# The edge stage of a four-layer graph network in another order: pair sums and node chunks later on each engine, gathers waited for one by one, batch norm inside the last transposition

### What does this kernel compute?

```python
def _L3_gnn_ref(x, edge_index, edge_attr, W1, b1, W2, b2, gamma, beta):
    src, dst = (edge_index[0], edge_index[1])
    msg = jax.nn.relu(x[src] + edge_attr)
    agg = jax.ops.segment_sum(msg, dst, num_segments=x.shape[0])
    h = x + agg
    h = jax.nn.relu(h @ W1 + b1) @ W2 + b2
    h = x + h
    mean = h.mean(axis=0)
    var = h.var(axis=0)
    return (h - mean) * jax.lax.rsqrt(var + BN_EPS) * gamma + beta
...
x = _layernorm(x + _L3_gnn_ref(x, edge_index, edge_attr_512, ...), axis=-1)
```

### Which lines change?

Each engine's loop of the edge stage runs over 51 steps (NG + LATE) in place of 42, and the parts of a step come in another order. TensorE scatters group g before it turns the pair of g - 2 and g - 1; ScalarE rectifies g before it copies that pair out; VectorE adds a pair's windows two steps later than before. A chunk's two matmul steps start three steps later (at_chunk), and its second half and its sums are spread over two steps each; the sixth chunk's second half and the whole seventh now stand in the steps behind the 42nd. Each of a group's four gathers has a semaphore of its own and is waited for by its own addition, and each addition frees its quarter of the slot. Batch norm no longer rewrites hT: its four scales and shifts are computed once for all four feature blocks, laid out as diagonal matrices, and the last transposition becomes, for each 128x128 block, a matmul of ones with the shift's diagonal plus one of hT with the scale's.

```diff
@@ -54,12 +54,12 @@
 HOTS = 4
 XRING = 3
 NPAIR = NG // 2
+LATE = 9
 CSTEP = 180
 NODE_CUTS = [0] + [CSTEP * (i + 1) - 24 for i in range(6)] + [N]
 NCUT = len(NODE_CUTS) - 1
 CGROUPS = NG // NCUT
 CMAX = max(b - a for a, b in zip(NODE_CUTS, NODE_CUTS[1:]))
-HALF = N // 2
 XTILES = 4
 TLAG = 3
 EPS = 1e-5
@@ -207,7 +207,7 @@
 
         lo_col = sb("lo_col", [P, HOTS, TPG], F32)
         hot_w = at("hot_w", [P, RING, TPG, EW], F32, w11_at)
-        assert w11_at + RING * TPG * EW * 4 <= w2_at
+        assert RING * TPG * EW <= 3 * D and w11_at + 4 * D * 4 <= w2_at
 
         zn = at("zn", [P, 2, D], F32, w2_at)
         h1 = at("h1", [P, KC, CMAX], F32, w2_at + 2 * D * 4)
@@ -220,6 +220,9 @@
         eps_s = sb("eps_s", [P, 1], F32)
         one_s = sb("one_s", [P, 1], F32)
         hot_abs = sb("hot_abs", [P, 2, P], BF16)
+        scale_d = at("scale_d", [P, KC, P], F32, w11_at)
+        shift_d = at("shift_d", [P, KC, P], F32, w11_at + D * 4)
+        ones_s = at("ones_s", [P, P], F32, w11_at + 3 * D * 4)
         stats = sb("stats", [P, 2, 6], F32)
         mv = sb("mv", [P, 2, 2], F32)
         std = sb("std", [P, 2], F32)
@@ -269,7 +272,7 @@
         x3_copied = sem("x3_copied")
         pre_done, h1_ready, h2_done = sem("pre_done"), sem("h1_ready"), sem("h2_done")
         ea_loaded = [sem(f"ea_loaded{i}") for i in range(RING)]
-        xg_loaded = [sem(f"xg_loaded{i}") for i in range(XRING)]
+        xg_loaded = [[sem(f"xg_loaded{i}_{r}") for r in range(TPG)] for i in range(XRING)]
         idx_seen = sem("idx_seen")
         add_done, relu_done, win_ready = sem("add_done"), sem("relu_done"), sem("win_ready")
         scat_done, zn_ready, turn_done, win_added = sem("scat_done"), sem("zn_ready"), sem("turn_done"), sem("win_added")
...
@@ -296,6 +299,13 @@
         def ea_rows(g):
 
             return edge_attr[g * GE:(g + 1) * GE, :].rearrange("(b p r) d -> p b (r d)", b=NB, r=2)
+
+        def at_chunk(q):
+
+            return CGROUPS * q + CGROUPS + 3
+
+        def halves(i):
+            return 2 * i, 2 * i + 1
 
         def chunk_ready(q):
 
@@ -458,11 +468,11 @@
 
             def gather(g):
                 slot = g % XRING
-                if g >= XRING:
-                    pool.wait_ge(add_done, g - XRING + 1)
                 for r in range(TPG):
+                    if g >= XRING:
+                        pool.wait_ge(add_done, TPG * (g - XRING) + r + 1)
                     pool.indirect_dma_start(out=xg[:, slot, r, :], out_offset=None, in_=x3_dram[:, :],
-                                            in_offset=bass.IndirectOffsetOnAxis(ap=srcT_i[:, r, g:g + 1], axis=0)).then_inc(xg_loaded[slot], 16)
+                                            in_offset=bass.IndirectOffsetOnAxis(ap=srcT_i[:, r, g:g + 1], axis=0)).then_inc(xg_loaded[slot][r], 16)
 
             for g in range(NG):
                 gather(g)
@@ -615,7 +625,7 @@
             act.copy(hT[:, :, :], x3T[:, :, :]).then_inc(x3_copied, 1)
 
             def rectify(g):
-                act.wait_ge(add_done, g + 1)
+                act.wait_ge(add_done, TPG * g + TPG)
                 act.activation(ea[g % RING][:, :, :], ea[g % RING][:, :, :], ACT.Relu).then_inc(relu_done, 1)
 
             def evac_pair(m):
@@ -633,26 +643,22 @@
                     act.wait_ge(h2_done, q * KC)
                 act.activation(h1[:, f, 0:n], ps[:, 2 + f % 2, 0:n], ACT.Relu, bias=cols[:, 1, f:f + 1]).then_inc(h1_ready, 1)
 
-            for g in range(NG):
-                if g % 2 == 0 and g:
+            for g in range(NG + LATE):
+                if g < NG:
+                    rectify(g)
+                if g % 2 == 0 and 2 <= g <= NG:
                     evac_pair(g // 2 - 1)
-                rectify(g)
-                q, step_in = divmod(g - CGROUPS, CGROUPS)
-                if q >= 0 and step_in in (1, 2):
-                    for f in (2 * step_in - 2, 2 * step_in - 1):
-                        hidden_chunk(q, f)
-            evac_pair(NPAIR - 1)
-            for f in range(KC):
-                hidden_chunk(NCUT - 1, f)
-
+                for q in range(NCUT):
+                    if g in (at_chunk(q) + 1, at_chunk(q) + 2):
+                        for f in halves(g - at_chunk(q) - 1):
+                            hidden_chunk(q, f)
+
+            act.wait_ge(bn_step, 2 * KC)
+            act.activation(bn_t[:, 0, :], bn_mv[:, :, 1:2].rearrange("p c a -> p (c a)"), ACT.Sqrt, bias=eps_s[:, 0:1]).then_inc(bn_sq, 1)
+            act.wait_ge(bn_ready, 1)
             for cc in range(KC):
-
-                nodes = slice(0, N if cc < KC - 1 else HALF)
-                act.wait_ge(bn_step, 2 * cc + 2)
-                act.activation(bn_t[:, 0, cc:cc + 1], bn_mv[:, cc, 1:2], ACT.Sqrt, bias=eps_s[:, 0:1]).then_inc(bn_sq, 1)
-                act.wait_ge(bn_ready, cc + 1)
-                act.activation(hT[:, cc, nodes], hT[:, cc, nodes], ACT.Identity, bias=bn_t[:, 3, cc:cc + 1],
-                               scale=bn_t[:, 2, cc:cc + 1]).then_inc(hn_ready, 1)
+                ins = act.activation(shift_d[:, cc, :], ident[:, :], ACT.Identity, scale=bn_t[:, 3, cc:cc + 1])
+            ins.then_inc(hn_ready, 1)
 
             def normalise(j):
                 act.wait_ge(nmr_ready, j + 1)
@@ -946,14 +952,15 @@
                 dve.wait_ge(win_cleared, 2)
 
 
+            dve.memset(ones_s[:, :], 1.0).then_inc(ones_set, 1)
+
             def add_rows(g):
 
                 s, slot = g % RING, g % XRING
-                dve.wait_ge(xg_loaded[slot], 16 * TPG * (g // XRING + 1))
                 dve.wait_ge(ea_loaded[s], 16 * (g // RING + 1) + 16 * (g == NG - 1))
                 for r in range(TPG):
-                    ins = dve.tensor_tensor(ea[s][:, r, :], ea[s][:, r, :], xg[:, slot, r, :], ALU.add)
-                ins.then_inc(add_done, 1)
+                    dve.wait_ge(xg_loaded[slot][r], 16 * (g // XRING + 1))
+                    dve.tensor_tensor(ea[s][:, r, :], ea[s][:, r, :], xg[:, slot, r, :], ALU.add).then_inc(add_done, 1)
                 if g >= RING:
                     dve.wait_ge(scat_done, g - RING + 1)
                 dve.tensor_tensor(hot_w[:, s, :, :], iota_n[:, 0:EW].unsqueeze(1).to_broadcast([P, TPG, EW]),
@@ -983,38 +990,30 @@
                 if q == NCUT - 1:
                     ins.then_inc(bn_step, 1)
 
-            for g in range(NG):
-                add_rows(g)
-                if g % 2 == 0 and g:
-                    add_pair(g // 2 - 1)
-                q, step_in = divmod(g - CGROUPS, CGROUPS)
-                if q >= 0 and step_in in (4, 5):
-                    for cc in (2 * step_in - 8, 2 * step_in - 7):
-                        add_chunk(q, cc)
-            add_pair(NPAIR - 1)
-
-            def bn_finish(cc):
-                dve.wait_ge(bn_sq, cc + 1)
-                one = slice(cc, cc + 1)
-                chain = [dve.reciprocal(bn_t[:, 1, one], bn_t[:, 0, one]).then_inc(bn_calc, 1)]
-                dve.wait_ge(bn_calc, 3 * cc + 1)
-                dve.tensor_tensor(bn_t[:, 2, one], bn_t[:, 1, one], cols[:, 3, one], ALU.mult).then_inc(bn_calc, 1)
-                dve.wait_ge(bn_calc, 3 * cc + 2)
-                dve.tensor_tensor(bn_t[:, 1, one], bn_mv[:, cc, 0:1], bn_t[:, 2, one], ALU.mult).then_inc(bn_calc, 1)
-                dve.wait_ge(bn_calc, 3 * cc + 3)
-                dve.tensor_tensor(bn_t[:, 3, one], cols[:, 4, one], bn_t[:, 1, one], ALU.subtract).then_inc(bn_ready, 1)
-                if cc < KC - 1:
-                    return
-                dve.wait_ge(bn_ready, cc + 1)
-                dve.tensor_scalar(hT[:, cc, HALF:N], hT[:, cc, HALF:N], bn_t[:, 2, one], bn_t[:, 3, one], ALU.mult, ALU.add).then_inc(hn_ready, 1)
+            for g in range(NG + LATE):
+                if g < NG:
+                    add_rows(g)
+                if g % 2 == 0 and 4 <= g <= NG + 2:
+                    add_pair(g // 2 - 2)
+                for q in range(NCUT - 1):
+                    if g in (at_chunk(q) + 5, at_chunk(q) + 7):
+                        for cc in halves((g - at_chunk(q) - 5) // 2):
+                            add_chunk(q, cc)
 
             for cc in range(KC):
                 add_chunk(NCUT - 1, cc)
                 dve.wait_ge(bn_step, 2 * cc + 1)
                 dve.bn_aggr(bn_mv[:, cc, :], bn_st[:, cc, :, :].rearrange("p q s -> p (q s)")).then_inc(bn_step, 1)
-                if cc:
-                    bn_finish(cc - 1)
-            bn_finish(KC - 1)
+            dve.wait_ge(bn_sq, 1)
+            dve.reciprocal(bn_t[:, 1, :], bn_t[:, 0, :]).then_inc(bn_calc, 1)
+            dve.wait_ge(bn_calc, 1)
+            dve.tensor_tensor(bn_t[:, 2, :], bn_t[:, 1, :], cols[:, 3, :], ALU.mult).then_inc(bn_calc, 1)
+            dve.wait_ge(bn_calc, 2)
+            dve.tensor_tensor(bn_t[:, 1, :], bn_mv[:, :, 0:1].rearrange("p c a -> p (c a)"), bn_t[:, 2, :], ALU.mult).then_inc(bn_calc, 1)
+            dve.wait_ge(bn_calc, 3)
```

(40 more changed lines are left out.)

### What does the profiler show before the change?

How to read it: one execution, slowest core, us unless ns; L and a number is a source line. 1 busy time by engine, 2 the same in 40 slices (tenths; PEclk the granted TensorE clock), 3 DMA queues, 4 the chain that set the end, 5 groups by cost and what they waited for, 6 DMA issues and landing times.

```text
span 710.4 us, 8318 instructions
## 1 busy us (share of the span) xinstructions
PE 529.7 (75%) x2388; PEld 350.5 (49%) x2388; DVE 403.4 (57%) x953; ACT 246.0 (35%) x392; POOL 314.9 (44%) x359
## 2 busy tenths in 40 slices
PE   1587887898998999799981576667676777768753
PEld 1343332898888883699771113335142343425542
DVE  1599886466754859311571555636638455645167
ACT  1534445112046314511023433333343332342245
POOL 7468886900001203750005776674765655570000
PEclk9789999899999999899995659969897877999775
DMA  7700000000000210000838999997988989570003
GB/s 216 226 1 1 1 0 3 2 0 0 1 1 1 79 41 0 2 0 0 341 133 324 313 371 378 326 358 266 343 300 297 333 259 353 172 204 17 1 1 144
DMA packets 35654, 103.19 MB, mean 145 GB/s; under 512 B 6559, under 2 KB 7201, under 8 KB 35610
## 3 DMA queue, kind: packets, MB, share of 16 engines
q1 hardware_dynamic: 22170, 58.59, 22.9%
q0 software_dynamic: 13440, 44.05, 18.6%
HBM read 97.51 MB, written 5.12 MB: 144 GB/s over the span
## 4 chain that ended last, share of the span: by engine, by line
PE 50%; DVE 15%; ACT 14%; issue 10%; POOL 6%; DMA 3%; DVEq 1%; POOLq 0%; ACTq 0%; SPq 0%
PE ps L1117 16%; PE ps L1237 10%; PE ps L1142 8%; ACT ea L619 7%; PE ps L1258 6%; DVE ea L955 4%; PE ps L1269 3%; POOL hot_lo L389 2%; DVE x3T L971 2%; POOL xg L464 2%; DVE stats L845 2%; DVE xn L865 2%; ACT countsT L555 2%; PE ps L1046 2%; DMA xn<-in_x_dram 2%
## 5 line engine op out<-in xcount | busy, mean ns | idle before, releaser
L464 POOL DMA_INDIRECT xg<-x_dram,srcT_i x168 | 167.0, 994 | 160.0 <-issue 113.6
L1237 PE MATMUL ps<-ea,hot_w 128*32 128x512 f32 x336 | 110.6, 800 | 82.8 <-ACT ea L619 82.8
L955 DVE TENSOR_TENSOR ea<-ea,xg 128x512 f32<-128x512 f32 x168 | 105.8, 690 | 23.8 <-DMA xg<-x_dram,srcT_i 23.8
L619 ACT ACTIVATE ea<-ea 128x2048 f32<-128x2048 f32 x42 | 80.3, 1912 | 79.0 <-DVE ea L955 79.0
L971 DVE TENSOR_TENSOR x3T<-x3T,ps 128x128 f32 x84 | 24.2, 289 | 115.8 <-PE ps L1247 107.4
L1237 PEld LDWEIGHTS ps<-ea,hot_w 128*32 128x32 f32 x336 | 19.0, 128 | 140.7 <-ACT ea L619 84.7
L389 POOL TENSOR_SCALAR hot_lo<-iota_n,lo_col 128x128 bf16<-128x128 f16 x84 | 56.8, 686 | 8.6 <-POOL lo_col L385 8.6
L1074 PE MATMUL ps<-hot_code,hot_lo 128*128 128x380 bf16 x168 | 38.4, 356 | 23.4 <-POOL hot_lo L389 12.2
L749 DVE TENSOR_SCALAR hot_code<-iota_n,codeT 128x380 bf16<-128x380 f16 x168 | 51.7, 367 | 3.9 <-issue 3.8
L1117 PE MATMUL ps<-counts,xs_hi 128*128 x120 | 44.7, 373 | 4.5 <-POOL xs_lo L428 4.5
L1117 PE MATMUL ps<-counts,u_hi 128*128 x120 | 43.9, 366 | 5.2 <-issue 5.2
(11 more groups left out here) (172 smaller groups left out, 924.9 us busy)
## 6 DMA issues: line engine op xcount, KB each, us to landing
ea<-in_edge_attr_dram SPq DMA_DIRECT2D x41, 1024.0 KB, 7.3
w_s<-in_L_gnn_W_dram SPq DMA_DIRECT2D x5, 1024.0 KB, 11.8
xg<-x_dram,srcT_i POOLq DMA_INDIRECT x168, 5.2
xn<-in_x_dram SPq DMA_DIRECT2D x3, 768.0 KB, 13.1
x_dram<-xn SPq DMA_DIRECT2D x9, 256.0 KB
out_dram<-xn SPq DMA_DIRECT2D x9, 256.0 KB
w_s<-in_L_gnn_W_dram SPq DMA_DIRECT2D x2, 512.0 KB, 9.2
b_b<-in_L_gnn_b_dram SPq DMA_DIRECT2D x3, 256.0 KB, 5.4
```

Of the source, the lines that this page charges most:

```text
L464: pool.indirect_dma_start(out=xg[:, slot, r, :], out_offset=None, in_=x3_dram[:, :], in_offset=bass.IndirectOffsetOnAxis(ap=srcT_i[:, r, g ...
L619: act.activation(ea[g % RING][:, :, :], ea[g % RING][:, :, :], ACT.Relu).then_inc(relu_done, 1)
L955: ins = dve.tensor_tensor(ea[s][:, r, :], ea[s][:, r, :], xg[:, slot, r, :], ALU.add)
L1237: ins = pe.matmul(ps[at_w:at_w + EW, 4 + g // 2 % 2, :], hot_w[:, g % RING, 2 * b + r, :], ea[g % RING][:, 2 * b + r, :], start=(r == 0), ...
```

### How long did it take before?

| | |
|---|---|
| median of 3 runs | 713.32 us (709.23 to 714.06) |
| profiled execution | 712.12 us, span 710.4 us |
| first gather issued, last group's additions end | 378.38, 657.4 us |
| 41 issues of ea, 168 issues of xg | 1024 KB each, 7.3 us and 5.2 us to landing |
| POOL L464 | 168 instructions, 167.0 us busy, 994 ns each |
| chunks' first matmuls, L1258, start at | 513.70, 554.57, 595.33, 633.05 us |
| last pair: turned, added to x3T | 662.97, 664.22 to 665.8 us |
| seventh chunk: L1258, L1269 | 665.83 for 7.79 us, 674.13 for 5.54 us |
| batch norm: last chunk sum ready, first L1295 | 679.67, 687.15 us |
| last L865 (a tile's residual sum) | 704.20 us |
| granted TensorE clock, 650 to 680 and 680 to 710 us | 0.83 and 0.57 |

### What was expected?

The prediction took a ring of waits to bound the edge loop, then transfers at 356 GB/s and later GpSimd's issues. -27 + 2 - 3.5 + 9, about -19, gave 694 us from 713.3; range 682 to 707, 8 times in 10.

### What happened to the run time?

Run time went down by 7.0%.

The changed kernel takes 662.49 us (median of 10 runs, 659.9 to 664.55) against 712.78 us for the kernel before beside it: a ratio of 0.930, 95% interval 0.9275 to 0.9323, or 50 us less. The profiled execution has a span of 661.0 us.

What follows compares the result with a forecast made beforehand.

Steps and rivals of the forecast that it cites:

- What bounded the loop before: Edge loop: no engine full; VectorE stood 94.3 us for the pair to be turned, GpSimd 46.5 us while VectorE stood.
- What would bound it next: Edge loop: transfers at 356 GB/s, 5.9 us a group; after the feature loads GpSimd's four issues, 5.2 us.
- the ring: Edge loop: circle of waits from VectorE's addition through rectify, scatter, copy and turn, about 6.75 us a step.
- The size of the loop's gain: Edge loop: about 20 us less over 24 middle steps, some 8 over the last eight; 27 us less in all.
- The seventh chunk: Behind the loop: sixth chunk's second matmuls, 5.3 us, replace a 1.9 us wait; a warmer clock gives part back: plus 2.
- Batch norm: After the last chunk: scales computed once and hT no longer rewritten, minus 3.5 of the 7.5 us.
- The last transposition: At the end: TensorE sets about 2.45 us a tile for ten tiles instead of 1.8, low clock at start: plus 9.

### Why the forecast had the direction and the waits right, but the next limit wrong and less than half the size

The main cause: VectorE adds a pair's sums two steps later, so it no longer stands for a pair that TensorE has yet to scatter and turn, and GpSimd no longer stands for VectorE. With that one line taken back the changed kernel took 723.15 us instead of 662.49, VectorE's wait for the turned pair was 126.2 us instead of 3.3, and GpSimd's wait for VectorE 60.5 us instead of 3.7.

That shows that the gain needs this line, not that the line is enough. Neither the line nor the later chunks were tried alone in the kernel before. By the program the two belong together: a chunk's first matmuls wait for that chunk's last pair sum, which VectorE now makes two steps later, so at their old place TensorE would stand for it. In the diff these matmuls moved by just the two steps, not by three (the rest of a chunk's work moved by three to five). What each of the two is worth without the other stays open. The other parts of the change were taken back one at a time, and none of them moved the time by more than 3 us.

Point by point:

- **What bounded the loop before: right.** The forecast put 94.3 us of VectorE's waits and 46.5 us of GpSimd's on the pair sum that stood in the way, and both all but vanished.
- **What would bound it next: this is the step that failed.** The forecast said that once the ring opened the transfers would take over, at 356 GB/s, so 5.9 us for a group's 2.1 MB, and that GpSimd's issues would set the pace only after the feature loads were through. The changed kernel moved 383 to 397 GB/s and issued a group every 5.3 us (222.6 us from first to last issue): GpSimd's four issues, each 1.03 us long on average and 0.30 us from the next, are the limit from the start. With half of the features left out of the later loads the rate fell to about 300 GB/s, and the issues still took 220.7 us. At 5.3 us a group 2.1 MB are 396 GB/s, so the rate follows from the issues and not the other way round.
  The trace before already spoke against 356 GB/s as a ceiling. From 400 to 420 us, where GpSimd still issued nearly without a stop (15.1 of 20 us busy), the core moved 398 GB/s:

```profile
400.00:420.00 20.00, 11.77 (x28) 2.37 (x28) 10.83 (x24) 6.77 (x5) 15.12 (x17) 0.61 1.02 398
```

  The 356 GB/s came from the 40 us behind that, where GpSimd was busy 25.8 of 40 us and already stood for VectorE. Its DMA busy share of 0.98 looked like a full engine, but a share near 1 went with 356 GB/s there and with 397 after the change, and with 303 GB/s it still read 0.90.
  The Trainium skill says in "Perfetto Trace Analysis", section "Identifying the Most-Contended Engine", that occupancy is misleading for the 16 DMA engines and that HBM utilization, which is a rate, should be used instead. These three pairs of share and rate agree. The same page of the Trainium skill gives in section "Roofline" about 435 GB/s as what one active core's DMA engines can move. By that figure 2.1 MB take 4.8 us, an estimate that lies below GpSimd's 5.3 us; the 397 GB/s measured here stay under it.
- **The size of the loop's gain: too small for that reason and one more.** It was put at 27 us: 20 us over 24 middle groups at 5.9 us each, and 8 us over the last eight at 5.2 (28 by these terms). It was 47.5 us: the last addition ended at 609.9 us instead of 657.4. VectorE's additions of the tenth and of the thirty-fourth group show where it came from, first before and then after (start and length in us; the four additions of a group are one line):

```profile
440.78 2.49 DVE L955 TENSOR_TENSOR ea<-ea,xg 128x512 f32<-128x512 f32 x4
601.26 2.49 DVE L955 TENSOR_TENSOR ea<-ea,xg 128x512 f32<-128x512 f32 x4
```

```profile
440.09 2.49 DVE L963 TENSOR_TENSOR ea<-ea,xg 128x512 f32<-128x512 f32 x4
568.75 2.52 DVE L963 TENSOR_TENSOR ea<-ea,xg 128x512 f32<-128x512 f32 x4
```

  From the one to the other 24 groups took 160.5 us and take 128.7, that is 5.4 us each instead of the 5.9 of the forecast: 31.8 us saved where 20 were expected. This is the wrong limit. The last eight took 53.7 us and take 38.6: 15 us saved where 8 were expected. They went from 6.7 to 4.8 us each, since before the change VectorE was also behind with full slots: its last addition ended 19.9 us after the last gather was issued, and now it ends 6.7 us after. The first ten groups saved 3 us from the first gather on, and the first gather itself came 2 us later; there GpSimd had kept its pace before the change too.
- **The seventh chunk: small miss.** Two us more were expected for the sixth chunk's second matmuls in the tail; it became 0.9 less. They take 5.05 us, but the seventh chunk's first matmuls then took 5.4 instead of 7.8 us. The granted clock was 1.00 while they ran, and had been since 600 us, against 0.70 before; and TensorE had no gap of 1.7 us ahead of that chunk as before (the forecast read it as 1.9).
- **Batch norm: right.** 3.7 us less between last chunk and first tile, 3.5 forecast. With the old batch norm put back into the changed kernel that stretch was 7.5 us again.
- **The last transposition: oversized.** Nine us more were expected, 2.6 came. Sixteen weight loads and matmuls of a tile were priced at 2.45 us, from loads of 0.15 us beside 180-column matmuls. At 128 columns the two matmul instructions of one f32 matmul and their two loads took 0.22 us, so a tile's eight take 1.8 us, just VectorE's own cadence, and TensorE stayed hidden. Only the first tile cost: from its first matmul to VectorE 3.5 us instead of 1.15, at a granted clock of 0.50 from 635 to 638 us. From 639 to 657 us the clock was 1.00, with TensorE busy 15.6 of 18 us. Over the plain transpositions it was 0.50, in the kernel before (687 to 705 us, busy 8.0 of the last 15 us) and also with the old batch norm and transpositions put back into the changed kernel (640 to 655 us, busy 7.8 of 15). So the dearer work came with a faster clock of its own.

The forecast named the slots freed by quarters beside VectorE's lag as what opens the ring, but gave them no price of their own, and none was due: with the single waits for the gathers, and nothing else of the change, they left the old kernel at 712.77 us (0.9985 of its time, interval 0.9953 to 1.0016), and with them taken out of the changed kernel it took 659.81 us. ScalarE's and TensorE's new order inside a step is no cause either, 661.76 us without it. Nor is the new batch norm: with the old one the changed kernel took 663.08 us.

The interval of 682 to 707 us missed on the fast side, since its loop was limited by a rate that the DMA engines had reached while GpSimd waited, and its last transposition by a price from wider matmuls. Of the 31.5 us of error 20.5 are the loop (47.5 against 27), 6.4 the last transposition, 2.9 the seventh chunk; the rest is rounding and the spread of the runs.

The windows behind the clock figures, of the end after, of the end before, and of the end of the changed kernel with the old batch norm and plain transpositions:

```profile
635.00:638.00 3.00, 2.89 (x13) 2.92 (x14) 0.00 (x0) 0.01 (x1) 0.00 (x0) 0.50 0.02 5
639.00:657.00 18.00, 15.61 (x141) 15.39 (x139) 16.71 (x50) 9.37 (x19) 0.00 (x0) 1.00 0.30 112
```

```profile
690.00:705.00 15.00, 7.95 (x29) 4.95 (x28) 14.14 (x42) 8.65 (x17) 0.00 (x0) 0.50 0.32 122
```

```profile
640.00:655.00 15.00, 7.84 (x29) 4.95 (x28) 14.14 (x42) 8.64 (x17) 0.00 (x0) 0.50 0.32 122
```

### What carries over to other kernels?

When an in-order engine feeds a ring and also consumes a later stage's result, place that consumption a full round trip later in its order. In the changed kernel taking that one line back cost 60 us, and finer semaphores on the ring were worth nothing. To forecast what such a change gives, price the issues of each engine (count times issue time with its gap) and compare with the transfers. For their ceiling look for the fastest stretch of the trace, where the issuing engine did not wait, and not at the rate or busy share of a stretch where it did. Look at the loop's end by itself as well: the time from the last load issued to its last use shrinks when the consumer keeps up.

### What did the runs show of the hardware that was not expected?

- The mean busy share of the DMA engines does not measure their headroom: 0.98 with 356 GB/s, 1.03 with 397, 0.90 with 303. A gather's median time to landing rose from 5.2 to 7.4 us as the rate went up, and with half of the later features left out it was 5.2 us again.
- An indirect DMA of 128 rows of 2 KB holds GpSimd for 0.95 us at the median plus 0.30 us to the next, whether the core moves 300 or 397 GB/s.
- A 128x128x128 f32 matmul, two matmul instructions with their weight loads, took 0.22 us in a row at the granted clock of 1.00. A plain f32 transposition of the same block took 0.28 us (1.12 us for four) at 0.50.
